# A graph layer and a mixture of experts on one core: blocks named by slots, two lists of blocks, more buffers, and sorted rows of 136 values in place of 260

**Profiler page.** One profiled execution on the slowest core, in us unless ns is written; L12 is line 12 of the kernel. 1 busy time (PEld: TensorE's weight loads), 2 busy tenths in 40 slices (PEclk: granted clock), 3 DMA queues, 4 the chain that ended last, 5 costly groups with the idle time before them and its releaser, 6 DMA issues.

```text
span 570.6 us, 10145 instructions
## 1 busy us (share of the span) xinstructions
PE 439.5 (77%) x2728; PEld 373.0 (65%) x2728; DVE 260.4 (46%) x1169; ACT 189.2 (33%) x424; POOL 238.1 (42%) x336
## 2 busy tenths in 40 slices
PE   5799999999999999998200077778777677778872
PEld 5688999999999999997200055556555465557651
DVE  3345666666667666656620023343343433332341
ACT  3355455545554544552100022222222222222220
POOL 3222555555665555545620013444443433433342
PEclk9899999999999999999555557798998978875786
DMA  4340111111211111001123344455454545444440
GB/s 154 126 158 20 57 35 46 43 48 57 57 57 56 57 57 38 29 29 38 57 84 113 103 117 117 130 137 140 128 135 128 137 126 135 131 112 113 118 104 0
DMA packets 43844, 50.35 MB, mean 88 GB/s; under 512 B 6938, under 2 KB 38364, under 8 KB 43787
## 3 DMA queue, kind: packets, MB, share of 16 engines
q1 hardware_dynamic: 37806, 36.98, 24.1%
q0 software_dynamic: 5984, 12.74, 6.3%
HBM read 33.06 MB, written 18.39 MB: 90 GB/s over the span
## 4 chain that ended last, share of the span: by engine, by line
PE 54%; DMA 15%; SPq 13%; issue 8%; DVE 3%; POOL 3%; ACT 1%; POOLq 0%; DVEq 0%
PE chain_ps L804 10%; DMA out_dram<-block_out,block_rows 8%; DMA block_rows<-sorted_rows 6%; PE pair_ps L756 6%; PE pair_ps L757 5%; PE pair_ps L758 5%; PE pair_ps L784 5%; PE pair_ps L867 4%; SPq L300 3%; PE h_ps L854 3%; PE ax_ps L765 3%; SPq L332 2%; SPq L303 2%; SPq L301 2%; PE route_ps L825 2%
## 5 line engine op out<-in xcount | busy, mean ns | idle before, releaser
L432 POOL DMA_INDIRECT out_dram<-block_out,block_rows x91 | 88.8, 976 | 182.4 <-DVE block_out L622 169.3
L722 ACT ACTIVATE block_hid<-h_ps,block_up 128x128 f32<-128x128 f32 x182 | 56.8, 363 | 223.5 <-PE h_ps L854 221.5
L423 POOL DMA_INDIRECT sorted_rows<-rows,dest x64 | 62.9, 982 | 72.0 <-DVE dest L567 57.3
L617 DVE SCALAR_TENSOR_TENSOR block_sum<-pair_ps,block_rows 128x128 f32<-128x128 f32 x91 | 31.9, 351 | 112.5 <-PE pair_ps L867 112.5
L867 PE MATMUL pair_ps<-down_sb,block_hid 128*128 x364 | 76.5, 341 | 0.0
L854 PE MATMUL h_ps<-block_xt,block_up 128*128 128x128 f32 x364 | 70.5, 328 | 0.0
L804 PE MATMUL chain_ps<-w_sb,h_t 128*128 128x128 f32 x512 | 67.5, 275 | 0.0
L704 ACT ACTIVATE h_t<-pair_ps 128x512 f32<-128x512 f32 x64 | 38.2, 597 | 87.0 <-PE pair_ps L758 87.0
L804 PEld LDWEIGHTS chain_ps<-w_sb,h_t 128*128 128x128 f32 x512 | 64.7, 191 | 3.0
L867 PEld LDWEIGHTS pair_ps<-down_sb,block_hid 128*128 128x128 f32 x364 | 56.8, 223 | 13.3 <-issue 5.3
L845 PE MATMUL turn_ps<-ident,block_rows 128*128 128x128 f32 x46 | 16.8, 365 | 62.2 <-DMA block_rows<-sorted_rows 62.2
(11 more groups left out here) (130 smaller groups left out, 732.0 us busy)
## 6 DMA issues: line engine op xcount, KB each, us to landing
block_rows<-sorted_rows SPq DMA_DIRECT2D x91, 130.0 KB, 2.1
block_up<-in_pair_up SPq DMA_DIRECT2D x91, 129.0 KB, 2.1
x_sb<-in_x SPq DMA_DIRECT2D x16, 256.0 KB, 3.0
sorted_rows<-empty_rows SPq DMA_DIRECT2D x29, 130.0 KB, 1.9
down_sb<-in_pair_down SPq DMA_DIRECT2D x1, 3584.0 KB, 13.9
out_dram<-block_out,block_rows POOLq DMA_INDIRECT x91
sorted_rows<-rows,dest POOLq DMA_INDIRECT x64, 2.7
w_raw<-in_gnn_w SPq DMA_DIRECT2D x1, 512.0 KB, 5.0
```

The costliest lines, as they stand in the source:

```text
L423: nc.gpsimd.indirect_dma_start(out=sorted_rows, out_offset=bass.IndirectOffsetOnAxis(ap=dest[group % 2][:, b:b + 1], axis=0), in_=rows[r][ ...
L432: nc.gpsimd.indirect_dma_start(out=out, out_offset=bass.IndirectOffsetOnAxis(ap=block_rows[r][:, ID_AT:ID_AT + 1].bitcast(u32), axis=0), i ...
L722: last = nc.scalar.activation(block_hid[j % 2][:, t * P:(t + 1) * P], block_hid_ps[j % 2][:, t * P:(t + 1) * P], ACT.Gelu, bias=block_up[r ...
```

**Starting point.**

| what | value |
| --- | --- |
| time, median of 3 runs | 579.11 us (576.98 to 582.41) |
| the profiled execution: its time, and its span | 572.37 us, 570.6 us |
| busy: TensorE, VectorE, GpSimd, ScalarE | 439.5, 260.4, 238.1, 189.2 us |
| granted TensorE clock: 20 to 275 us, 275 to 320 us, 360 to 460 us, 460 to 560 us | 0.99, 0.50, 0.91, 0.78 |
| TensorE busy in those four stretches | 247.26 of 255, 4.19 of 45, 74.95 of 100, 80.25 of 100 us |
| blocks weighed by VectorE (L617) from 360 to 560 us | 82, one in 2.44 us |
| SyncE's issues of L301 at the start of the blocks, where it waits for no buffer | 329.48, 331.68, 333.89, 336.10 us |
| busy share of the DMA engines, 360 to 460 us | 0.49 |

**Computes.**

```python
h = relu(slconv(layernorm(x), adj, adj, W1))      # slconv: (adj * S) @ (x @ W)
h = relu(slconv(h, adj, adj, W2))
x = x + slconv(h, adj, adj, W3)

tokens = layernorm(x)                             # (v - mean) / sqrt(var + 1e-5)
probs = softmax(tokens @ router_w.T)
rw, re = top_k(probs, 2)
rw = rw / max(rw.sum(-1), 1e-12)
out = tokens
for e in range(8):
    h = gelu(tokens @ w1[e] + b1[e])
    out = out + combine[:, e:e+1] * (h @ w2[e] + b2[e])
x = x + out
```

**Patch.**

- A block is named by one number, its slot (128 rows of `sorted_rows`); the pair is worked out from it as `(slot * 993) >> 16`. Slots are read from the list eight at a time.
- There are two lists. The first is made in the last step of the graph stage, from the counts of 13 groups, and names 25 full blocks. The second, of 67, is made behind block 6, while blocks run. The last two groups' routing is interleaved with the first blocks.
- ScalarE issues the 28 stretches of empty rows, two behind each block from block 12 on; SyncE waits for them ahead of its load of block 37.
- A row has 136 values in place of 260: the residual is not stored. A row holds the mean and the spread plus one, and ScalarE remakes the sum as `xhat * (spread + 1) + mean` for each block.
- 12 buffers of rows and results in place of 6, 8 of up weights; one PSUM tile for turned blocks in place of two; 92 blocks in place of 91.

```diff
-    BLOCKS = TOKENS // P + PAIRS - 1
-    ROW = 2 * F + 4
-    BLOCK_BUFS = 6
+    BLOCKS = TOKENS // P + PAIRS
+    EARLY_GROUPS = 13
+    EARLY = EARLY_GROUPS * T // P - (PAIRS - 1)
+    LISTS = ((0, EARLY), (EARLY, BLOCKS))
+    SURE = TOKENS // P - (PAIRS - 1)
+    AT_ONCE = 8
+    ROW = F + 8
+    BLOCK_BUFS = 12
+    UP_BUFS = 8
...
+        def load_slots(engine, j):
+            _, values = nc.values_load_multi_w_load_instructions(
+                listed[list_of(j)][0:1, chunk_of(j)], engines=[engine], min_val=0, max_val=NOWHERE,
+                skip_runtime_bounds_check_because="the smaller of NOWHERE and a sum that is not below zero")
+            return values
+        def pair_of(slot):
+            return (slot * 993) >> 16
...
-            def load_block(j):
-                r = j % BLOCK_BUFS
+            def load_block(j, slot):
+                r, u = j % BLOCK_BUFS, j % UP_BUFS
                 if j >= BLOCK_BUFS:
                     sp.wait_ge(block_stored[r], block_landed(j - BLOCK_BUFS))
-                first = sp.value_load(listed[0:1, 1, j:j + 1], min_val=0, max_val=NOWHERE)
                 sp.dma_start(block_rows[r][:],
-                             sorted_rows[bass.ds(first, P), :]).then_inc(block_rows_loaded[r], DONE)
-                pair = sp.value_load(listed[0:1, 0, j:j + 1], min_val=0, max_val=PAIRS - 1)
-                sp.dma_start(block_up[r][:],
-                             pair_up[bass.ds(pair, 1)].rearrange("o p h -> (o p) h")).then_inc(block_up_loaded[r], DONE)
+                             sorted_slots[bass.ds(slot, 1)].rearrange("o p w -> (o p) w")
+                             ).then_inc(block_rows_loaded[r], DONE)
+                if j >= UP_BUFS:
+                    sp.wait_ge(block_hid_ready, j - UP_BUFS + 1)
+                sp.dma_start(block_up[u][:],
+                             pair_up[bass.ds(pair_of(slot), 1)].rearrange("o p h -> (o p) h")
+                             ).then_inc(block_up_loaded[u], DONE)
...
-            sp.wait_ge(ends_known, 1)
-            for group in range(GROUPS - ROW_BUFS, GROUPS):
-                sp.wait_ge(rows_placed[group % ROW_BUFS], rows_landed(group))
-            for q in range(PAIRS):
-                end = sp.value_load(ends_int[0:1, q:q + 1], min_val=0, max_val=NOWHERE - P)
-                sp.dma_start(sorted_rows[bass.ds(end, P), :], empty_rows[:]).then_inc(ends_filled, DONE)
-            sp.wait_ge(nowhere_filled, DONE)
-            sp.wait_ge(ends_filled, PAIRS * DONE)
-            sp.wait_ge(list_ready, 1)
+            slots_at = ()
             for j in range(BLOCKS):
-                load_block(j)
+                if j == 0:
+                    sp.wait_ge(nowhere_filled, DONE)
+                    for group in range(EARLY_GROUPS - ROW_BUFS, EARLY_GROUPS):
+                        sp.wait_ge(rows_placed[group % ROW_BUFS], rows_landed(group))
+                    sp.wait_ge(list_ready, 1)
+                if j == EARLY:
+                    for group in range(GROUPS - ROW_BUFS, GROUPS):
+                        sp.wait_ge(rows_placed[group % ROW_BUFS], rows_landed(group))
+                    sp.wait_ge(list_ready, 2)
+                if j == SURE:
+                    sp.wait_ge(ends_filled, PAIRS * DONE)
+                if chunk_of(j) is not None:
+                    slots_at, chunk_at = load_slots(mybir.EngineType.SP, j), j
+                load_block(j, slots_at[j - chunk_at])
...
             def residual(group):
+                pool.wait_ge(rstd2_done, group + 1)
+                nc.gpsimd.tensor_tensor(spread2[:], var2[:], rstd2[:], ALU.mult).then_inc(spread_done, 1)
                 pool.wait_ge(xhat2_done, group + 1)
                 to = rows[group % ROW_BUFS]
-                nc.gpsimd.tensor_tensor(to[:, :, F:2 * F], x1[:], to[:, :, 0:F], ALU.add).then_inc(base_done, 1)
+                nc.gpsimd.tensor_copy(to[:, :, MEAN_AT], moments2[:, :, 0])
+                pool.wait_ge(spread_done, group + 1)
+                nc.gpsimd.tensor_tensor(to[:, :, SPREAD_AT], spread2[:], one[:], ALU.add).then_inc(base_done, 1)
...
             def block_weigh(j):
                 dve.wait_ge(block_y_product, j + 1)
+                dve.wait_ge(block_base_ready, j + 1)
...
                 nc.vector.scalar_tensor_tensor(block_sum[:], y[:, 0:F], block_rows[r][:, W_AT:W_AT + 1],
-                                               block_rows[r][:, F:2 * F], ALU.mult, ALU.add).then_inc(block_half, 1)
+                                               block_base[j % 2][:], ALU.mult, ALU.add).then_inc(block_half, 1)
...
+            add_graph(GROUPS - 1)
             block_turn_out(0)
             block_turn_out(1)
-            for j in range(BLOCKS):
+            choose(GROUPS - 2)
+            block_turn_out(2)
+            block_weigh(0)
+            second_norm(GROUPS - 1)
...
+            list_slots(1)
+            for j in range(7, BLOCKS):
                 if j + 2 < BLOCKS:
                     block_turn_out(j + 2)
                 block_weigh(j)
+                if j == LIST_BEHIND:
+                    list_out(1)
...
             def block_hidden(j):
                 (the two Gelu activations as before)
+                act.wait_ge(block_rows_loaded[r], block_landed(j))
+                if j >= 2:
+                    act.wait_ge(block_half, j - 1)
+                nc.scalar.activation(block_base[j % 2][:], block_rows[r][:, 0:F], ACT.Identity,
+                                     bias=block_rows[r][:, MEAN_AT:MEAN_AT + 1],
+                                     scale=block_rows[r][:, SPREAD_AT:SPREAD_AT + 1]).then_inc(block_base_ready, 1)
...
+                    for q in range(filled, filled + FILLS_AT_ONCE):
+                        act.dma_start(sorted_rows[bass.ds(region_ends[q % AT_ONCE], P), :],
+                                      empty_rows[:]).then_inc(ends_filled, DONE)
...
             def block_turn(j):
-                if j >= 2:
-                    pe.wait_ge(block_xt_ready, j - 1)
-                nc.tensor.transpose(block_xt_ps[j % 2][:, 0:P], block_rows[r][:, 0:F], ident[:]).then_inc(block_turned, 1)
+                if j >= 1:
+                    pe.wait_ge(block_xt_ready, j)
+                nc.tensor.transpose(block_xt_ps[:, 0:P], block_rows[r][:, 0:F], ident[:]).then_inc(block_turned, 1)
...
+            run_blocks(-2, 2)
+            turn(GROUPS - 1)
+            run_blocks(2, 3)
+            rank_tokens(GROUPS - 2)
+            route(GROUPS - 1)
+            run_blocks(3, 6)
+            rank_tokens(GROUPS - 1)
+            run_blocks(6, BLOCKS)
```

More of the change, by code:

```diff
@@ L64, in gnn_moe_kernel @@
     ROW_BUFS = 3
-    BLOCK_BUFS = 6
+    BLOCK_BUFS = 12
+    UP_BUFS = 8
     ROUND = 1.5 * 2.0 ** 30
+    LIST_BEHIND = 10
+    FILL_BEHIND = 12
+    FILLS_AT_ONCE = 2
     ctx = ExitStack()
@@ L95, in gnn_moe_kernel @@
         euler = sb("euler", [P, B])
+        one = sb("one", [P, B])
         empty_rows = sb("empty_rows", [P, ROW])
@@ L153, in gnn_moe_kernel @@
         dest = [sb(f"dest{i}", [P, B], u32) for i in range(2)]
-        PAD = 16
+        PAD = 32
         counts = sb("counts", [P, PAIRS])
         rounded = sb("rounded", [P, PAIRS])
[L158 to L164, removed]
@@ L165, in gnn_moe_kernel @@
-        row_part = sb("row_part", [P, 1])
-        listed = sb("listed", [1, TOP, P], u32)
+        full = sb("full", [P, PAIRS])
+        listed_full = sb("listed_full", [P, PAIRS])
+        slots = [sb(f"slots{i}", [P, CLASSES[i]]) for i in range(2)]
+        sums = [sb(f"sums{i}", [P, PAD + 2 * PAIRS]) for i in range(2)]
+        begin = [sb(f"begin{i}", [P, CLASSES[i]]) for i in range(2)]
+        passed = [sb(f"passed{i}", [P, CLASSES[i]]) for i in range(2)]
+        first = [sb(f"first{i}", [P, CLASSES[i] + 1]) for i in range(2)]
@@ L284, in block_landed, with up_landed, list_of, chunk_of @@
             return (j // BLOCK_BUFS + 1) * DONE
+        def up_landed(j):
+            return (j // UP_BUFS + 1) * DONE
+        def list_of(j):
+            return 0 if j < EARLY else 1
+        def chunk_of(j):
+            low, high = LISTS[list_of(j)]
+            if (j - low) % AT_ONCE:
+                return None
+            return slice(j - low, min(j - low + AT_ONCE, high - low))
+        def load_slots(engine, j):
[5 more added lines that the diff above has]
+            return (slot * 993) >> 16
+        assert all((v * 993) >> 16 == v // SLOTS for v in range(NOWHERE + 1))
         block = ctx.enter_context(nc.Block())
@@ L349, in _ @@
                 nc.gpsimd.memset(some_rows[:, :, ID_AT + 1:], 0.0)
-            nc.gpsimd.memset(first_row[:], float(NOWHERE))
+            nc.gpsimd.memset(first[0][:], float(NOWHERE))
+            nc.gpsimd.memset(first[1][:], float(NOWHERE))
+            nc.gpsimd.memset(slots[1][:], 1.0)
             nc.gpsimd.memset(sums[0][:], 0.0)
@@ L354, in _ @@
             nc.gpsimd.memset(neg_one[:], -1.0)
+            nc.gpsimd.memset(one[:], 1.0)
```

(182 more changed lines are left out.)

105 lines of the change are left out of this document (55 added, 50 removed).

**Forecast.** It took the late first block (329.4 us) and SyncE's load issue (2.2 us of 2.44 us a block) as bounds. Sum: 270 + 3 + 8 + 92 x 1.95 = 460 us, plus 4 and 8: 472 us, range 456 to 498.

**After the run.** Change in run time: -23.8%.

The changed kernel takes 441.49 us (median of 4 runs, 439.22 to 442.01). The kernel before, run beside it, took 578.05 us (576.0 to 582.41). The ratio is 0.7622, with a 95% interval of 0.7569 to 0.7676: about 136 us less.

The account below looks back on a forecast made before the run.

Parts of the forecast that it names:

- start to the first block: 270 + 3: Graph stage's matmuls end near 270 us; making the first list there adds 3 us before blocks start.
- first ten blocks with the interleaved routing: 8 + 10 x 1.95: Block start: 8 us added for last groups' routing, second list and ScalarE's 28 issues; blocks at 1.95 us each.
- the other 82 blocks: 82 x 1.95: Remaining blocks: TensorE becomes the limit, at about 1.95 us a block with semaphores.
- last down product to the last store landed: End of the kernel: 4 us added for the last store.
- median above the profiled span: Whole kernel: 8 us added because the median stands that far above the profiled span.
- TensorE's own time for a block: Blocks on TensorE: 1.79 us needed for one, read from 403.93 to 405.72; about 1.95 us with semaphores.
- SyncE's 2.2 us a block: SyncE's queue: issuing a block's two loads takes 2.2 us without buffer waits, list reads 0.28 + 0.15 us each.
- covering the store's delay: Block buffers: twelve buffers cover the store's delay; no separate time was given for this.
- at most 1.8 us: SyncE's queue: one batched read replaces sixteen single ones, bringing SyncE to at most about 1.8 us a block.
- ScalarE's extra operation: Blocks on ScalarE: extra operation like a Gelu of 0.36 us, ScalarE at about 1.1 us, off the path.
- The strongest way to the slower side: ScalarE loading tables every block: 3.7 us a block, about 630 us; called unlikely, chance of slower overall 0.02.
- the clock: TensorE's clock should stay up, since the long idle stretch at 0.50 is gone.

**Why the prediction was wrong.**

The main cause of the measured outcome: two limits on how fast blocks were loaded were lifted together, and the wait ahead of the first block was taken away. SyncE's queue had spent two single list reads a block, and the round of six buffers stood right beneath it. With the list reads put back alone the changed kernel took 502.5 us, with six buffers alone 500.1 us, against 441.5 us. The kernel before took 559.7 us, 2.7% less, with batched reads alone, and 477.6 us (ratio 0.837) with batched reads and 12 buffers. In the trace of the changed kernel, the first block starts at 274.3 us in place of 329.4 us; this 55 us is read from the two traces and wasn't undone by a run of its own. The last of those runs bounds it: it had the new pace and the old start, and it took 36 us longer by its time and some 43 us by its ratio. The earlier start is worth about that much and not 55 us, as the first ten blocks now share their time with routing.

The direction was forecast rightly, but 441.5 us lies under the range of 456 to 498 us, which was put around 472 us. Term by term:

| term of the sum | predicted us | measured us | difference |
| --- | --- | --- | --- |
| start to the first block: 270 + 3 | 273 | 274.3 | +1.3 |
| first ten blocks with the interleaved routing: 8 + 10 x 1.95 | 27.5 | 35.7 (274.3 to 310) | +8.2 |
| the other 82 blocks: 82 x 1.95 | 159.9 | 118.8 (310 to 428.8) | -41.1 |
| last down product to the last store landed | 4 | 4.5 (to 433.3) | +0.5 |
| from there to the end | 0 | 6.9 | +6.9 |
| median above the profiled span | 8 | 1.3 | -6.7 |
| sum | 472.4 | 441.5 | -30.9 |

**The step that failed: TensorE's own time for a block.** It was put at 1.79 us and, "with semaphores", at 1.95 us. Measured: 1.41 us from one block to the next at full clock, 1.45 us on average over 310 to 428.8 us. The 1.79 us was read from one block in a stretch where TensorE had just waited 1.12 us for a load. It ran from the start of the turn to the printed end of the last matmul. That counts two things which a TensorE that never waits doesn't pay. The first is in the last four matmuls: they are printed with 0.71 us, but the next block begins 0.55 us behind their start (0.16 us). The second lies between the start of the up product and that of the bias product: 0.72 us in that block of the kernel before, and 0.54 us in the changed kernel (0.18 us).

```profile
404.09 0.62 PE L854 MATMUL h_ps<-block_xt,block_up 128*128 128x128 f32 x4
...
404.81 0.28 PE L863 MATMUL pair_ps<-b_sb,ones 3*128 x1
```

This second part takes both a list read on TensorE's own queue and a wait for a load just before. The kernel before reads the list there for each block and mostly waits for loads: 0.71 us is its median behind a wait. With SyncE's reads batched, it shows 0.73 us in blocks behind such a wait and 0.54 us in the others (medians over blocks at full clock). A wait without the read costs nothing there. In the changed kernel with SyncE's single reads put back, where TensorE reads eight slots at a time, it is 0.55 us even behind a wait of 2.57 us:

```profile
405.58 0.33 PE L991 MATMUL ax_ps<-ident,block_rows 128*128 128x128 f32 x1 [2.57 <-DMA block_rows<-sorted_rows]
...
405.75 0.62 PE L1000 MATMUL h_ps<-block_xt,block_up 128*128 128x128 f32 x4
...
406.30 0.28 PE L1009 MATMUL pair_ps<-b_sb,ones 3*128 x1
```

And with TensorE's list read for each block put back alone, and no waits for loads, it became 0.64 us, and the kernel took 447.1 us. The remaining 0.04 us of the difference between 1.79 and 1.41 us lies between the turn and the up product. Nothing like the 0.16 us that was added for semaphores shows in the 1.41 us.

**Right, but with the limits mis-ranked.** The prediction named SyncE's 2.2 us a block as what bound the blocks, and mentioned the buffers only as covering the store's delay. SyncE did fall far enough, to about 1.1 us a block, better than the "at most 1.8 us". But the queue was one of two limits: with SyncE's reads batched and nothing else changed, its time moved into waits for stores, from 20.9 to 105.6 us. Both limits stand in the kernel before's own chain of waits from 360 to 560 us, the stores and loads with 34.5% and SyncE's queue (L300 to L304) with 23.8%:

```profile
by line: DMA out_dram<-block_out,block_rows 19.4%; DMA block_rows<-sorted_rows 15.1%; issue 14.7%; PE pair_ps L867 9.2%; SPq L300 8.1%; PE h_ps L854 7.1%; SPq L303 5.5%; SPq L301 5.3%; SPq L304 4.9%; PE pair_ps L863 2.8%; DVE block_out L622
```

The Trainium skill, "DMA: Bandwidth & Descriptors", section on the anatomy of one DMA, has a fixed cost of about 2.0 us for a transfer issued by GpSimd, most of it the confirmation that the data have landed. The trace is near it: the loads here, which SyncE issues, took a median 2.1 us to land in the kernel before, and the waits for GpSimd's stores that stood in the chain of the changed kernel with six buffers were 2.4 to 3.2 us long in a stretch of 40 us. By an estimate from these rows, a load and such a wait together take 4.5 to 5.3 us of a buffer's round, and six buffers leave only 6 x 1.41 = 8.5 us for the whole round if a block is to take 1.41 us; the measured round was 14 us.

**Right: ScalarE's extra operation stays off the path,** though it was mis-sized. It was put at a Gelu's 0.36 us and took 0.49 us. ScalarE was busy 62.2 of the 90 us from 330 to 420 us and waited for TensorE in nearly all the rest. The Trainium skill, "ScalarE: Activation LUTs", section "What ACT_TABLE_LOAD costs", gives about 93 ns for each operand that is one value per partition; the residual has two, scale and bias, and the Gelu one. The two durations, 0.490 and 0.364 us, differ by 0.126 us, so the trace agrees roughly. The strongest way to the slower side, a table load in every block, didn't happen: the changed kernel has two table loads, as the one before. The Trainium skill, on the same page in the section "Table sets: the hidden batching unit", says that cheap functions such as identity are in every set, and the trace agrees with its two loads.

**Half right: the clock.** The idle stretch at 0.50 is gone, and from 310 us on the clock is 0.99 to 1.00. But from 275 to 310 us it is 0.77 and then 0.59, and the interleaved stage cost 16.2 us where 8 us were added for it; TensorE was busy 27.4 of its 35.7 us. The chain of waits of the changed kernel from 280 to 312 us shows it (start, duration, what):

```profile
287.54 0.85 PE h_ps L996 x4
288.39 0.32 PE pair_ps L1005
288.71 1.15 PE pair_ps L1009 x4
...
300.72 0.23 DVE sums L676
300.98 0.23 DVE sums L676
...
304.11 0.45 PE ax_ps L987
```

Between the routing's small products TensorE waited 1.9 us for VectorE, and then ran the blocks at the lower level of 1.2 GHz: a block took 2.54 to 2.57 us from turn to turn (287.08, 289.65, 292.19), not 1.41. The second list's twenty or so small VectorE operations stand in the chain once more, from about 299 to 303.7 us, and TensorE waits 3.2 us for a copy of a turned block that stands behind them.

**The ends: a term left out, and one too large.** The 4 us for the last store were right: SyncE's wait for the last store ends at 433.3 us, 4.5 us behind the last down product, and in the kernel before at 563.4 us, 4.0 us behind it. What the sum left out is the end of GpSimd's own queue, a DRAIN instruction of 9.8 us (9.7 us before) that outlasts the stores by about 7 us, in both kernels. The changed kernel, then the kernel before (what, count, min/median/max in ns, start in us):

```profile
L82 POOLq DRAIN  x1: 9838/9838/9838, 430.2 to 430.2; - x1
L82 SPq COMPARE_BRANCH  x1: 38/38/38, 433.3 to 433.3; - x1
```

```profile
L69 POOLq DRAIN  x1: 9742/9742/9742, 560.6 to 560.6; - x1
L69 SPq COMPARE_BRANCH  x1: 41/41/41, 563.4 to 563.4; - x1
```

What the DRAIN does in that time isn't shown. And 8 us were added since the kernel before's median, 579.1 us, stood that far above the span of its profiled execution, 570.6 us. But that execution's own time was 572.4 us: 1.8 us lie between a run's span and its time, and the rest was one run being faster than the median. For the changed kernel it is 1.3 us. These two errors cancel by luck.

**What contributed nothing that the pace of the blocks shows:** the short rows and the residual made on ScalarE. With rows of 260 values the changed kernel took 445.5 us at the same 69 blocks in 100 us, and with the stored residual, batched reads and 12 buffers the kernel before ran its blocks at 1.41 us.

**What to carry to other kernels.**

Where a producer queue looks like the limit, look at once for the limit beneath it: a few short waits of that queue for a free buffer say that the round of the buffers is nearly as long, and that lifting one of them alone gives little (2.7% here for the queue, against 16% for both). The share of stores and loads in the chain of waits says the same. An engine's own time for a unit of work is the distance from one unit's start to the next where its input is always there, not from first start to last printed end in a stretch where it has just waited. A scalar read on an engine's own queue can hide while the engine runs ahead and show behind a wait. Scalars that steer DMAs are read in batches.

**What the runs showed of the hardware.**

The list read of eight values at once took a median 0.54 us on SyncE's queue, 13 times in the run; a read of one took 0.28 us, plus 0.15 us of register work, and with two of them for each block the issues stood about 1.14 us apart in place of 0.54 us. In the lines of the changed kernel for the batched read (min/median/max in ns):

```profile
L323 SPq TENSOR_LOAD <-listed x13: 292/537/735, 267.9 to 413.2; - x13
```

Doubling the bytes of the rows' load (68 to 130 KB) left the pace at 1.45 us a block, with the DMA engines busy 0.83 of the time and 236 GB/s moved: the number of buffers and the issue queue set the pace, not the bytes. With nothing left to store, GpSimd's queue still took about 7 us more to end its DRAIN, in both kernels.
